# Layer 1's two halves in PSUM banks of their own, with new instruction orders

**Profiler page.** The page is one execution under the profiler, slowest core; times in us unless marked ns, Lnnn a source line. Parts: engine busy times, 40 slices in busy tenths (PEclk is TensorE's granted clock), DMA queues, the critical chain, the costliest instruction groups (busy, mean ns, idle before and its releaser), DMA issues.

```text
span 139.0 us, 3045 instructions; the slowest of 8 cores (137.4 to 139.0 us)
## 1 busy us (share of the span) xinstructions
PE 128.6 (93%) x977; PEld 103.0 (74%) x977; DVE 92.7 (67%) x291; ACT 93.9 (68%) x226; POOL 73.2 (53%) x121
## 2 busy tenths in 40 slices
PE   6689989999999999999999999999999999697870
PEld 6467757464555388968699989999899989477850
DVE  2049999996496858679158756789657487356352
ACT  4198987866868969998957656483797695143540
POOL 7632898457921085993998953456552700201201
PEclk9999999999999999999999999999999999999999
DMA  4789777100491000000000000000000000000001
GB/s 75 176 241 294 265 191 158 73 5 2 119 320 75 0 0 5 0 0 0 0 5 2 0 2 0 5 0 0 5 0 0 0 2 7 0 0 5 0 0 38
DMA packets 4127, 7.19 MB, mean 52 GB/s; under 512 B 720, under 2 KB 1936, under 8 KB 4112
## 3 DMA queue, kind: packets, MB, share of 16 engines
q1 hardware_dynamic: 4112, 7.00, 17.8%
HBM read 6.87 MB, written 0.13 MB: 50 GB/s over the span
## 4 chain that ended last, share of the span: by engine, by line
PE 77%; issue 6%; DVE 5%; ACT 5%; DMA 3%; POOL 2%; POOLq 0%; SPq 0%; DVEq 0%; ACTq 0%
PE ps L693 13%; PE ps L695 11%; PE ps L694 11%; PE ps L769 8%; PE ps L782 7%; PE ps L743 6%; DMA wqk<-in_wqk 3%; PE ps L848 2%; ACT kstack L581 2%; PE ps L721 2%; PE ps L741 2%; PE ps L789 1%; POOL ln_root L459 1%; ACT low L526 1%; ACT up_hi L532 1%
## 5 line engine op out<-in xcount | busy, mean ns | idle before, releaser
L488 POOL TENSOR_TENSOR hid_lo<-hid,hid_hi 128x256 fp32r<-128x256 f32 x39 | 27.9, 741 | 18.5 <-ACT hid_hi L606 16.0
L1048 DVE TENSOR_REDUCE negmax<-ps 128x1 f32<-128x512 f32 (+3 forms) x44 | 25.2, 633 | 3.2 <-PE ps L743 3.0
L545 ACT ACTIVATE work<-ps 128x512 f32<-128x512 f32 x40 | 22.3, 600 | 6.1 <-PE ps L769 6.0
L693 PE MATMUL ps<-x_hi,up_hi 128*128 128x256 f32 x88 | 26.0, 295 | 0.1
L694 PE MATMUL ps<-x_lo,up_hi 128*128 128x256 f32 x88 | 24.7, 281 | 0.0
L695 PE MATMUL ps<-x_hi,up_lo 128*128 128x256 f32 x88 | 24.7, 281 | 0.0
L598 ACT ACTIVATE tanh<-ps 128x256 f32<-128x256 f32 x44 | 16.6, 387 | 10.4 <-PE ps L695 9.8
L459 POOL TENSOR_TENSOR ln_root<-ln_var,power 128x1 f32<-128x1 f32 (+1 forms) x12 | 7.2, 603 | 28.3 <-DVE ln_var L1000 28.3
L743 PE MATMUL ps<-kstack,qstack 128*128 128x128 f32 (+3 forms) x64 | 19.0, 382 | 0.0
L1131 DVE TENSOR_TENSOR hid<-tanh,ps 128x256 f32<-128x256 f32 x33 | 13.5, 418 | 8.3 <-ACT tanh L598 7.6
L693 PEld LDWEIGHTS ps<-x_hi,up_hi 128*128 128x128 f32 x88 | 16.6, 188 | 1.6 <-issue 1.1
(11 more groups left out here) (164 smaller groups left out, 262.2 us busy)
## 6 DMA issues: line engine op xcount, KB each, us to landing
raw<-in_up SPq DMA_DIRECT2D x4, 384.0 KB, 5.9
raw<-in_up SPq DMA_DIRECT2D x4, 320.0 KB, 4.6
raw<-in_down SPq DMA_DIRECT2D x2, 384.0 KB, 6.0
raw<-in_down SPq DMA_DIRECT2D x2, 320.0 KB, 5.0
f<-in_f SPq DMA_DIRECT2D x2, 256.0 KB, 5.6
raw<-in_mask SPq DMA_DIRECT2D x1, 384.0 KB, 6.2
down_last<-in_down SPq DMA_DIRECT2D x1, 384.0 KB, 6.8
xT<-in_xT SPq DMA_DIRECT2D x2, 128.0 KB, 3.3
```

Source lines behind the costliest of these rows:

```text
L488: gp.tensor_tensor(hid_lo[:, i % N_HID, :], hid[:, i % N_HID, :], hid_hi[:, i % N_HID, :].bitcast(FP32), ALU.subtract).then_inc(pool_hidlo, 1)
L545: sc.activation(work[:, n % NU, :], ps[:, EXACT_BANKS[n], :], ACT.Exp, scale=SCALE0).then_inc(act_exp, 1)
L693: mm(dst, hi, vhi, start=start, stop=False, skip_group_check=True)
L1048: ve.tensor_reduce(negmax[:, t, g0:g0 + hn, h], ps[:, MAX_BANKS[j], 0:hn * n].rearrange("p (g n) -> p g n", g=hn), axis=AX.X, op=ALU.max, ...
```

**Old kernel.**

| | us |
|---|---|
| time, median of 3 runs | 140.37 (140.26 to 141.28) |
| the profiled execution's own time | 140.7 |
| its span on the slowest core | 139.0 (all cores 137.4 to 139.0) |
| TensorE matmul busy | 128.6 (93%) |
| VectorE busy | 92.7 (67%) |
| ScalarE busy | 93.9 (68%) |
| GpSimd busy | 73.2 (53%) |

**Computes.**

```python
x = L0_attn_x                                             # 4 x 512 x 128
x = _layernorm(x + _L0_attn_ref(x, ...))                  # 16 query heads, 4 key heads, causal
x = _layernorm(x + _L0_ffn_ref(x, gate_w, w1, w2, w3))    # top 2 of 4 open experts, hidden 704
x = _layernorm(x + _L1_attn_ref(x, Wq, Wk, Wv))           # one head, query width 64, causal
x = _layernorm(x + _L1_ffn_ref(x, W1, b1, ...))           # 512 wide, sine of the hidden, relu
```

**Modification.** Every layer 1 step takes the bank of its half, and the waits that kept half 1 from overwriting what half 0 still had to read are gone. The orders of all four engines are new; of these, the ends of the PE and DVE orders are shown, from the last tiles of half 1's experts on, and the start of the ACT order. The runs of zero matmuls near the end are renamed `keep` and write the shared bank.

```diff
-V_BANK, WARM_BANK = 4, 6
+V_BANK, WARM_BANK = 4, 7
-L1_BANKS, V1_BANKS, S1_BANKS = (1, 3, 4), (4, 2), (1, 0)
-H1_BANKS = (L1_BANKS[1], SHARED_BANK)
+X1_BANKS, Q1_BANKS, C1_BANKS = (1, 6), (3, 2), (4, 7)
+V1_BANKS, S1_BANKS, H1_BANKS = (4, 7), (1, 0), ((3, 1), (2, 6))
...
 PE_ORDER
-    x3_turn:0 down:38-39 ffn_up:0 down:40-41 up:43 down:42-44 y_turn:6 down:45-47 ffn_down:0 warm:22 own_turn:1
-    x2_turn:1 queries1:1 masks1:1 scores1:1 warm:19 values1:1 probs1_turn:1 warm:9 attend1:1 warm:25 x3_turn:1 warm:3
-    ffn_up:1 warm:47 ffn_down:1
+    probs1_turn:0 up:40 attend1:0 y_turn:5 down:36-38 up:41-42 down:39-40 x3_turn:0 down:41 ffn_up:0 up:43 y_turn:6
+    down:42-47 ffn_down:0 keep:22 own_turn:1 x2_turn:1 queries1:1 masks1:1 scores1:1 keep:19 values1:1 probs1_turn:1
+    keep:9 attend1:1 keep:25 x3_turn:1 keep:3 ffn_up:1 keep:47 ffn_down:1
 ACT_ORDER
-    low_part:5-7 weight_high:0 low_part:8-9 weight_high:1 keys_out:4 weight_high:2 first_part:0 keys_out:5
-    weight_high:3 keys_out:6-7 weight_high:4 rows_in:0 exp:0 first_part:1 weight_high:5 exp:1-3 rows_in:1
+    low_part:5-7 keys_out:4 weight_high:0-4 first_part:0 keys_out:5 low_part:8-9 keys_out:6-7 weight_high:5 rows_in:0
+    first_part:1 exp:0-3 rows_in:1 exp:4-7 weight_high:6-7 exp:8 uT_out:0 exp:9 weight_high:8 first_part:3 exp:10
 DVE_ORDER
-    x3_out:0 hidden:40 y_sum:5 wrap:0-1 hidden:41 activate:0-1 hidden:42-43 y_sum:6-7 x2_variance:1 x2_out:1
-    own_turned:1 queries1_out:1 residual4:0 maxima1:1 probs1_out:1 own_rows:1 residual3:1 x3_out:1 wrap:2-3
-    activate:2-3 residual4:1 y_out_rows:0-1
+    y_sum:5 x3_out:0 hidden:40-41 wrap:0 y_sum:6 wrap:1 hidden:42-43 activate:0-1 y_sum:7 x2_variance:1 x2_out:1
+    residual4:0 own_turned:1 queries1_out:1 maxima1:1 probs1_out:1 own_rows:1 residual3:1 x3_out:1 wrap:2-3
+    activate:2-3 y_out_rows:0 residual4:1 y_out_rows:1
...
+            def keep(n):
+                pe.wait_ge(dve_ysum, 2 * E - 1)
+                for _ in range(n):
+                    mm(ps[:, SHARED_BANK, 0:P], zero_h[:], zero_h[:], start=True, stop=True)
...
 x2_turn
-                else:
-                    pe.wait_ge(act_x3T, 1)
 own_turn
-                else:
-                    pe.wait_ge(dve_act, 2 * s)
 values1
-                else:
-                    pe.wait_ge(dve_hid, 2 * NM)
 probs1_turn
-                    if k == half:
-                        shared_bank(dve_pT, 2 * s + 2)
 attend1
-                if s > 0:
-                    pe.wait_ge(dve_r4, s)
 ffn_up
-                if s > 0:
-                    pe.wait_ge(dve_act, 2 * s)
...
-                    if f == 2:
-                        shared_bank(dve_act, 2 * s + 2)
```

More of the change, by code:

```diff
@@ L135 @@
 PE_ORDER = """
[L136 to L145, removed]
@@ L146 @@
-    down:18-20 up:22-25 gate:1 up:26-27 down:21-22 y_turn:2 down:23 up:28-29 down:24-25 up:30-31 y_turn:3 down:26-27
-    up:32-33 down:28 up:34 down:29 own_turn:0 x2_turn:0 y_turn:4 down:30 masks1:0 queries1:0 up:35 scores1:0
-    down:31-33 values1:0 down:34-35 up:36 probs1_turn:0 up:37 attend1:0 down:36-37 up:38-39 y_turn:5 up:40-42
-    x3_turn:0 down:38-39 ffn_up:0 down:40-41 up:43 down:42-44 y_turn:6 down:45-47 ffn_down:0 warm:22 own_turn:1
-    x2_turn:1 queries1:1 masks1:1 scores1:1 warm:19 values1:1 probs1_turn:1 warm:9 attend1:1 warm:25 x3_turn:1 warm:3
@@ L151 @@
-    ffn_up:1 warm:47 ffn_down:1
+    stack_in:5-7 max_scores:0-6 stack_in:8 max_scores:7-9 stack_in:9 max_rows:0 max_scores:10-11 values_in:0
+    max_scores:12-13 unit:0-1 max_scores:14-16 unit:2-3 max_rows:1 max_scores:17-20 unit:4-5 max_scores:21-22 unit:6-7
+    max_scores:23 unit:8 max_scores:24 unit:9 max_scores:25 values:0 max_scores:26-27 unit:10 max_scores:28
+    heads_back:0 max_scores:29-30 unit:11 max_scores:31-32 max_rows:3 values:1 unit:12 values:2 max_scores:33
+    unit:13-14 max_scores:34 heads_back:1 unit:15 max_scores:35 unit:16 max_scores:36 unit:17 max_scores:37 unit:18
@@ new lines @@
+    max_scores:38-39 unit:19-20 max_scores:40-41 unit:21 z_turn:0 unit:22 values:3 project:0 unit:23-24 values:4
+    unit:25 max_scores:42-43 unit:26-27 x1_turn:0 values:5-6 up:0-1 weights1:0 heads_back:3 max_rows:2 up:2-3 unit:28
+    gate:0 unit:29-30 down:0-1 unit:31-32 up:4 unit:33 down:2 unit:34 up:5 unit:35 up:6 unit:36 z_turn:1 values:7-8
+    up:7 unit:37 up:8 project:1 unit:38-39 down:3-4 up:9-10 down:5 values:9 down:6 y_turn:0 up:11-12 heads_back:2
+    down:7 up:13-14 down:8-9 up:15-16 down:10-11 z_turn:2 up:17-18 down:12-13 project:2 up:19 down:14 y_turn:1
@@ new lines @@
+    down:15-16 up:20 x1_turn:1 down:17 up:21 x1_turn:2 down:18-20 up:22-24 gate:1 down:21 up:25-27 down:22 up:28
+    down:23 up:29 y_turn:2 down:24-25 up:30 down:26 y_turn:3 down:27 up:31-35 down:28 up:36 down:29 own_turn:0
+    x2_turn:0 down:30 queries1:0 up:37 masks1:0 scores1:0 down:31-32 y_turn:4 values1:0 down:33-35 up:38-39
+    probs1_turn:0 up:40 attend1:0 y_turn:5 down:36-38 up:41-42 down:39-40 x3_turn:0 down:41 ffn_up:0 up:43 y_turn:6
+    down:42-47 ffn_down:0 keep:22 own_turn:1 x2_turn:1 queries1:1 masks1:1 scores1:1 keep:19 values1:1 probs1_turn:1
@@ L152 @@
+    keep:9 attend1:1 keep:25 x3_turn:1 keep:3 ffn_up:1 keep:47 ffn_down:1
 """
 ACT_ORDER = """
-    low_part:5-7 weight_high:0 low_part:8-9 weight_high:1 keys_out:4 weight_high:2 first_part:0 keys_out:5
-    weight_high:3 keys_out:6-7 weight_high:4 rows_in:0 exp:0 first_part:1 weight_high:5 exp:1-3 rows_in:1
-    weight_high:6-7 exp:4 uT_out:0 exp:5-9 first_part:3 exp:10-11 rows_in:3 exp:12-13 uT_out:1 exp:14-20 zT_out:0
-    exp:21 weight_high:8 exp:22-27 x1_high:0 weight_high:9 x1T_out:0 first_part:2 tanh_out:0 uT_out:3 tanh_out:1
@@ L158 @@
[L158 to L167, removed]
@@ L168 @@
-    v1_out:1 load_sines:1 x3T_out:1 angle:2-3 sine:2-3 rectify:2-3
+    low_part:5-7 keys_out:4 weight_high:0-4 first_part:0 keys_out:5 low_part:8-9 keys_out:6-7 weight_high:5 rows_in:0
+    first_part:1 exp:0-3 rows_in:1 exp:4-7 weight_high:6-7 exp:8 uT_out:0 exp:9 weight_high:8 first_part:3 exp:10
+    rows_in:3 exp:11 weight_high:9 exp:12 uT_out:1 exp:13-21 zT_out:0 exp:22-27 x1_high:0 x1T_out:0 first_part:2
+    uT_out:3 tanh_out:0-1 wqk1_out:0 hidden_high:0-1 rows_in:2 tanh_out:2-3 exp:28-30 hidden_high:2 exp:31-32
@@ new lines @@
+    tanh_out:4 exp:33-34 hidden_high:3 tanh_out:5 gate_tanh:0 exp:35 tanh_out:6 hidden_high:4-5 exp:36 zT_out:1
+    hidden_high:6 weight_high:10 tanh_out:7 exp:37 tanh_out:8 weight_high:11 exp:38-39 tanh_out:9-10 hidden_high:7
+    yT_out:0 hidden_high:8-9 uT_out:2 load_sines:0 tanh_out:11-14 hidden_high:10-13 tanh_out:15-16 yT_out:1
+    hidden_high:14 zT_out:2 tanh_out:17 hidden_high:15-17 tanh_out:18-19 hidden_high:18 x1_high:1 hidden_high:19
+    x1T_out:1 yT_out:2 tanh_out:20 x1_high:2 tanh_out:21-22 x1T_out:2 tanh_out:23 hidden_high:20-22 tanh_out:24
@@ new lines @@
+    hidden_high:23 tanh_out:25-27 hidden_high:24 yT_out:3 hidden_high:25-26 phase_sines:0 gate_tanh:1 tanh_out:28
+    hidden_high:27 tanh_out:29 hidden_high:28 tanh_out:30-32 hidden_high:29-30 tanh_out:33-34 yT_out:4 tanh_out:35-36
+    x2T_out:0 hidden_high:31 tanh_out:37 hidden_high:32-33 probs1:0 v1_out:0 yT_out:5 hidden_high:34-35 tanh_out:38
+    hidden_high:36-37 tanh_out:39 hidden_high:38 tanh_out:40-41 x3T_out:0 yT_out:6 angle:0 tanh_out:42 angle:1
+    tanh_out:43 sine:0-1 rectify:0-1 load_exps:1 x2T_out:1 probs1:1 v1_out:1 load_sines:1 x3T_out:1 angle:2-3 sine:2-3
@@ L169 @@
+    rectify:2-3
 """
 DVE_ORDER = """
[L171 to L175, removed]
@@ L176 @@
-    y_sum:2 hidden:29 y_sum:3 hidden:30-31 x2_variance:0 hidden:32-33 x2_out:0 angles:1 own_turned:0 queries1_out:0
-    mixture:1 hidden:34 maxima1:0 y_sum:4 hidden:35 probs1_out:0 own_rows:0 hidden:36-37 residual3:0 hidden:38-39
-    x3_out:0 hidden:40 y_sum:5 wrap:0-1 hidden:41 activate:0-1 hidden:42-43 y_sum:6-7 x2_variance:1 x2_out:1
-    own_turned:1 queries1_out:1 residual4:0 maxima1:1 probs1_out:1 own_rows:1 residual3:1 x3_out:1 wrap:2-3
-    activate:2-3 residual4:1 y_out_rows:0-1
+    stack:0-7 maxima:0-8 stack:8-9 maxima:9-22 values_out:0 maxima:23-28 divide:0 maxima:29-34 divide:1 maxima:35-36
@@ new lines @@
+    z_variance:0 maxima:37 z_out:0 maxima:38-41 residual:0 x1_out:0 maxima:42-43 x1_low:0 picks:0 hidden:0-1 divide:3
+    z_variance:1 hidden:2 logits_out:0 choose:0 hidden:3-4 z_out:1 hidden:5-6 mixture:0 hidden:7-8 residual:1
+    hidden:9-12 divide:2 x1_out:1 z_variance:2 hidden:13-14 z_out:2 y_sum:0 hidden:15-17 residual:2 hidden:18-19
+    y_sum:1 x1_out:2 x1_low:1 hidden:20 x1_low:2 hidden:21 angles:0 hidden:22-24 logits_out:1 hidden:25-26 choose:1
+    hidden:27 y_sum:2 hidden:28-30 y_sum:3 x2_variance:0 mixture:1 hidden:31-33 angles:1 x2_out:0 own_rows:0 hidden:34
@@ L181 @@
+    own_turned:0 queries1_out:0 hidden:35-36 maxima1:0 y_sum:4 hidden:37 probs1_out:0 hidden:38 residual3:0 hidden:39
+    y_sum:5 x3_out:0 hidden:40-41 wrap:0 y_sum:6 wrap:1 hidden:42-43 activate:0-1 y_sum:7 x2_variance:1 x2_out:1
```

(66 more changed lines are left out.)

**Predicted.** TensorE was taken to bound the stretch with half 0 of layer 1, then a chain of single operations of half 1. 140.37 + 0.2 - 0.1 = 140.5 us, no change; range 139.7 to 141.5.

**After the run.** Change in run time: +3.5%.

| | before | after |
|---|---|---|
| time, us | 140.44 (140.26 to 141.28, 4 runs) | 145.72 (144.88 to 146.35, 4 runs) |
| ratio, 95% interval | | 1.0346 [1.0298, 1.0395]: slower |
| profiled execution: time, span of the slowest core | 140.7, 139.0 (core 4) | 144.88, 143.2 (core 7) |
| spans of all cores | 137.4 to 139.0 | 140.0 to 143.2 |
| granted clock over the span, by core | 0.991 to 1.00 | 0.971 to 1.00 |

What follows compares the result with a forecast made beforehand.

Steps and rivals of the forecast that it cites:

- The step that failed: Ahead of the first part of the row maxima: ScalarE does five instead of three weight splits, so no gain was counted.
- A step before this one: Before the saturated part, 8 to 40 us: the new order can win only TensorE's idle time, 1.11 us.
- The removed waits: Waits on reads of half 0 that are over long before half 1 gets there; they end no idle time in the tail.
- The saturated middle: Stretch where TensorE is busy 15.00 of 15.00 us from 90 to 105 us: matrix work the same, removed waits give nothing.
- The last residual of half 0: On VectorE near the end: it goes ahead of the copy of half 1's turned rows, which starts about 0.2 us later.
- the earlier first output rows: At the end: having the first output rows normalised sooner gives perhaps 0.1 us back, an estimate.
- The way to slower that was named: Half 0's two activate steps, ahead of the last expert sum: late sines add 1.17 us, giving about 141.8 us; held unlikely.

**Why the prediction was wrong.**

The change gives the two halves of layer 1 banks of their own, drops the waits between them, and brings new orders on all engines. The forecast was 140.5 us and no change; measured are 145.72 us, 3.5% slower.

**The main cause.** The new order at the very start of the kernel, far from layer 1, leaves TensorE idle for 1.5 to 2.8 us, around 18 us, ahead of the first step that uses the row maxima. After this the granted clock of TensorE falls to 0.50 for some us on seven of eight cores (in the profiled execution), in a stretch that is otherwise full of matmuls. With this order alone in the old kernel the time was 145.70 us against 140.83 (here and below the time behind "against" is that of the kernel before, run beside it). With 28 zero matmuls put into the idle stretch of the changed kernel, which make no step earlier, the clock stayed at 1.00 and the time was 142.68 us against 140.83. So of the 145.72 - 140.44 = 5.28 us, 5.28 - 1.85 = 3.4 us are the lower clock. The intervals of the two times leave 0.7 and 0.9 us of doubt, but the slowest core's clock gives the same: 0.50 from 20 to 26 us and 0.81 from 26 to 28 us, with 0.98 before, lose 3.4 us. In the same execution the step behind the idle stretch started at 18.75 us on that core and at 18.77 us on the one core whose clock held, and the first product of the experts at 52.7 and 49.5 us, 3.2 us apart. Of the other 1.85 us the later orders take 0.8 (141.62 us against 140.83 with the old order at the start put back), and the rest, 1.1 us by difference, is an estimate of what the late step costs by itself.

The Trainium skill (TensorE: Matmul & The Clock Gate, Part 1: The HAM clock gate) says that "the default state is throttled, and activity releases the throttle", with two levels, 1.2 and 2.4 GHz. By that an idle stretch can cost beyond its own length, and the trace agrees on seven cores: on the slowest the clock was 1.00 up to the idle stretch and 0.50, the lower level, from 20 to 26 us behind it. On the eighth it stayed at 1.00.

**The step that failed.** It was: "ScalarE now does five instead of three weight splits ahead of the first part of the row maxima, so I count nothing there." The place was right and its value wrong: only a gain was denied there, and a loss was not considered. A weight split is ScalarE's high part of an expert weight. The two extra ones, of 0.85 and 0.84 us with waits of 0.22 and 0.76 us for their loads, stand ahead of the low part of the last two stacks of queries, and the first of these stacks frees the bank that TensorE's next step needs. That the new order also puts these last two stacks behind nine maxima on VectorE did not enter the prediction at all. With these two splits moved back behind the low parts, on ScalarE alone, the changed kernel took 142.17 us against 141.02, and the clock held. With the two splits alone put ahead in the old kernel it took 142.04 us against 141.02, and the clock held too, so they are not enough by themselves. In the changed kernel the late stacks stand beside them, and GpSimd, which makes the low part of each weight split, does three of these instead of two ahead of its part of the row maxima. With the stacks early again and the splits of both engines left ahead, the wait was 2.1 us and the clock fell on all eight cores. The late stacks alone cost nothing that can be measured (141.36 us against 141.07). Whether the two splits and the late stacks suffice without the third low split stays open.

A step before this one was wrong in kind, too. The 1.11 us of TensorE's idle time from 8 to 40 us was read as what a new order could win. It was not asked what the order could lose there, and at what price when the clock reacts.

**What was right.** The removed waits gave nothing: the new banks without the waits, under the old orders, took 140.67 us against 140.83. The saturated middle took no longer: from the first to the last product of the experts' up weights it was 64.0 us before and after.

**Smaller terms.** The last residual of half 0, which now stands ahead of the copy of half 1's turned rows, was priced at 0.2 us and cost 0.04 (from the start of the x2 normalisation to that copy 1.41 us before and 1.45 us after): it starts 0.08 us before the end of the normalisation ahead of it and is spent while the copy waits for its own product. The 0.1 us that the earlier first output rows were to give back did not come: from the start of the last normalisation to the end of the span it was 139.0 - 136.66 = 2.34 us and is 143.2 - 140.81 = 2.39 us.

**The way to slower that was named** was not the one. The two activate steps of half 0, now directly ahead of the last expert sum, were to hold it up if the sines came late. They ended at 120.46 us, and the sum began at 120.56 us, right behind the end of the last product (120.53): within 0.1 us, as expected.

**What to carry to other kernels.**

When a change rewrites an order, read the whole order and not only the part that it is named after: for each engine ask what in-order work now stands ahead of the step that TensorE will wait for, above all steps that wait for loads. A wait of TensorE that looks short may cost more by the clock behind it than by its length (here 3.4 us behind 2.0 us on the slowest core), so price it with the clock, and look at the granted clock by stretch and by core before any busy share. Independent filler matmuls in a gap are a cheap test: if the clock holds and the time falls while no step comes earlier, the clock was the loss.

**What the runs showed of the hardware.**

The length of one idle stretch does not settle whether the clock falls. Ahead of the first row-maximum step core 3 of the changed kernel waited 2.8 us and kept 1.00, while core 4 waited 1.5 us and fell (0.63 from 20 to 22 us, 0.52 from 22 to 24). In the old kernel with the new order at the start the five cores with 2.2 us or more fell, and the three with 1.8 us or less did not. In the old kernel with only the two weight splits put ahead, core 6 waited 1.5 us and kept 1.00. With the filler, core 7 still waited 2.0 us behind it and kept 1.00. Waits of 1.1 to 1.2 us on every core cost no clock, in the old kernel with late stacks and in the changed one with the two splits put back. What else decides it in a single execution was not tried.
